# A transformer layer on one core: VectorE reordered in attention, and a new start

**Profile.** The page is one execution under the profiler, slowest core; times in us unless marked ns, Lnnn a source line. Parts: engine busy times, 40 slices in busy tenths (PEclk is TensorE's granted clock), DMA queues, the critical chain, the costliest instruction groups (busy, mean ns, idle before and its releaser), DMA issues. The chain is left out here.

```text
span 960.0 us, 22415 instructions
## 1 busy us (share of the span) xinstructions
PE 835.3 (87%) x8374; PEld 687.9 (72%) x8374; DVE 743.4 (77%) x2048; ACT 573.2 (60%) x1774; POOL 419.3 (44%) x371
## 2 busy tenths in 40 slices
PE   4798999998899989998999899989998988499475
PEld 2677788777777777777777777777777867367264
DVE  3488778788988898889888988898889866467255
ACT  2277667765776577657765776577657671035333
POOL 3353434436643664366436543654365323226400
PEclk9899999999999999999999999999999999889689
DMA  8452040205110302040000000000010099684376
GB/s 306 129 160 67 2 93 9 67 2 129 29 67 2 104 8 67 2 101 8 13 2 22 6 13 2 21 7 2 1 21 7 2 296 225 172 234 120 142 270 233
DMA packets 53306, 75.93 MB, mean 79 GB/s; under 512 B 10787, under 2 KB 45715, under 8 KB 53072
## 3 DMA queue, kind: packets, MB, share of 16 engines
q1 hardware_dynamic: 40304, 63.53, 21.5%
q10 hardware_dynamic: 7088, 6.88, 3.3%
q0 software_dynamic: 5808, 4.09, 1.5%
HBM read 52.33 MB, written 34.66 MB: 91 GB/s over the span
## 5 line engine op out<-in xcount | busy, mean ns | idle before, releaser
L613 ACT ACTIVATE probs_t<-tb 128x512 f32<-128x512 f32 x256 | 139.5, 601 | 188.4 <-PE tb L1346 188.2
L663 ACT ACTIVATE probs<-sc,neg_max 128x256 f32<-128x256 f32 x512 | 238.2, 506 | 16.1 <-DVE neg_max L810 15.6
L525 POOL TENSOR_TENSOR rope_a<-rope_a,rope_b 128x512 f32<-128x512 f32 x80 | 103.6, 1295 | 290.3 <-DVE rope_b L798 289.6
L804 DVE TENSOR_REDUCE row_max<-sc 128x4 f32<-128x1024 f32 x128 | 154.9, 1210 | 33.9 <-PE sc L1334 33.7
L1346 PE MATMUL tb<-ident,probs 128*128 128x128 f32 x1024 | 138.4, 277 | 14.4 <-issue 13.2
L1346 PEld LDWEIGHTS tb<-ident,probs 128*128 128x128 f32 x1024 | 112.5, 141 | 25.8 <-issue 17.3
L1360 PE MATMUL tb<-probs_t,v 128*64 128x256 f32 x1024 | 124.6, 385 | 0.0
L663 ACT ACTIVATION_READ_ACCUMULATOR probs<-sc,neg_max 128x1 f32 x512 | 122.2, 239 | 0.0
L1383 PE MATMUL op<-wo,heads_t 128*128 128x256 f32 x512 | 121.2, 380 | 0.8 <-DVE heads_t L833 0.8
L1334 PE MATMUL sc<-k_t,q_t 32*128 32x256 f32 x3072 | 110.6, 289 | 0.0
L1309 PE MATMUL pj<-ht_hi,w_hi 128*128 128x256 f32 x320 | 99.8, 312 | 9.2 <-DVE rope_b L798 7.4
(11 more groups left out here) (201 smaller groups left out, 1518.8 us busy)
## 6 DMA issues: line engine op xcount, KB each, us to landing
expert_rows_out<-zero SPq DMA_DIRECT2D x8, 1536.0 KB, 6.6
w_gate_up<-in_w_gate_up SPq DMA_DIRECT2D x16, 768.0 KB, 10.7
gathered<-expert_rows_out SPq DMA_DIRECT2D x8, 1536.0 KB, 8.0
w_down<-in_w_down SPq DMA_DIRECT2D x16, 384.0 KB, 13.0
expert_rows_in<-zero SPq DMA_DIRECT2D x1, 3264.0 KB, 12.9
mod_b<-modulation ACTq DMA_DIRECT2D x8, 384.0 KB
rows<-expert_rows_in SPq DMA_DIRECT2D x13, 192.0 KB, 7.7
w_raw<-in_wqkv SPq DMA_DIRECT2D x8, 256.0 KB, 8.2
```

The costliest lines, as they stand in the source:

```text
L525: nc.gpsimd.tensor_tensor(rope_a[:, job.par], rope_a[:, job.par], rope_b[:, job.par], ALU.add).then_inc(roped, 1)
L613: nc.scalar.activation(dst, tb[bank][:, :], ACT.Copy).then_inc(drained[bank], 1)
L663: nc.scalar.activation(probs[:, par, i, h], sc[:, h, i], ACT.Exp, bias=neg_max[:, par, h, i:i + 1], accum_out=row_sum[:, par, h, i:i + 1]) ...
L804: nc.vector.tensor_reduce(row_max[:, par, heads], sc[:, heads], AX.X, ALU.max).then_inc(row_max_done, 1)
```

**Old kernel.**

- time, median of 3 runs: 961.85 us (961.16 to 962.04)
- profiled execution, its time and its span: 962.0 us, 960.0 us
- TensorE busy in the span: 835.3 us (87%)
- VectorE, ScalarE, GpSimd busy: 743.4, 573.2, 419.3 us
- stretch 66 to 156 us (batch 0), 90 us: TensorE, VectorE busy: 85.30, 67.08 us
- stretch 494 to 588 us (one batch), 94 us: TensorE, VectorE, ScalarE, GpSimd busy: 86.20, 82.61, 64.36, 47.85 us
- granted TensorE clock in that stretch: 1.00
- last stretch, 800 to 960 us: TensorE busy, granted clock: 113.39 us, 0.86

**Computes.**

```python
mod = (silu(c) @ wmod).reshape(8, 6, 1, -1)
sa, ca, ga, sb, cb, gb = (mod[:, j] for j in range(6))
h = layernorm(x) * (1 + ca) + sa
q, k, v = rope(h @ Wq + bq) * s, rope(h @ Wk + bk) * s, h @ Wv + bv
scores = where(abs(i - j) <= 128, q @ k.T, -1e9)     # per head
probs = softmax(concat([scores, sink]))[..., :-1]
x = x + ga * (concat_heads(probs @ v) @ Wo + bo)
h = layernorm(x) * (1 + cb) + sb
x = x + gb * (routed_experts(h) + shared_expert(h))
```

**Modification.** VectorE and its neighbours in a step: the negated maxima are made for two heads with one instruction (two before), the sink's arguments with one for four heads (four before). The inverse sums come before the heads' output, and `widen_inverse` comes first in ScalarE's step. Parts of the routing that stood between the rope products of a step stand behind them; `shared_out` comes earlier among them, and the sigmoid's gate moves from before the maxima of step 4 to the end of step 3. `route_match` is six fused instructions instead of three wide ones. GpSimd adds the residual ahead of the last six scatters.

The first norm's modulation: ScalarE applies scale and bias where it copies the turned norm out of PSUM (features are on partitions there), instead of two GpSimd instructions and a load of `mod_a` for each batch.

The start: `Q0` and `Q1` are projected into banks of the scores, the first two of the six vectors are computed first and the other four after the projections, and TensorE multiplies a tile of ones where it would wait.

```diff
...
+        def unit_bank(job):
+            return pj[:, :] if job.score_bank is None else sc[:, job.score_bank].rearrange("p i s -> p (i s)")
...
-            def norm_modulate(b):
...
             def ht_high(b):
                 await_unit(act, norm_unit(b))
-                nc.scalar.activation(ht_hi[:].rearrange("p k s -> p (k s)"), pj[:, :], ACT.Copy).then_inc(ht_hi_done, 1)
+                if b == 0:
+                    act.wait_ge(mod_step, MOD_FIRST)
+                for m in range(KM):
+                    nc.scalar.activation(ht_full[:, m], pj[:, m * S:(m + 1) * S], ACT.Identity, bias=mod_c[:, 0, b, m:m + 1],
+                                         scale=mod_c[:, 1, b, m:m + 1]).then_inc(pj_read, 2)
+                act.wait_ge(pj_read, 4 * norm_unit(b).pj + 4)
+                nc.scalar.activation(ht_hi[:], ht_full[:], ACT.Copy).then_inc(ht_hi_done, 1)
...
             def negate_maxima(n, s, par, pair):
                 dve.wait_ge(row_max_done, 2 * n + pair + 1)
-                for h in (2 * pair, 2 * pair + 1):
-                    nc.vector.tensor_scalar(neg_max[:, par, h], row_max[:, par, h], -1.0, k["neg_sink"][:, s, h:h + 1],
-                                            ALU.mult, ALU.min).then_inc(neg_max_done, 1)
+                heads = slice(2 * pair, 2 * pair + 2)
+                nc.vector.scalar_tensor_tensor(neg_max[:, par, :, heads], row_max[:, par, :, heads], -1.0,
+                                               k["neg_sink"][:, s:s + 1, heads].to_broadcast((P, NT, 2)),
+                                               ALU.mult, ALU.min).then_inc(neg_max_done, 1)
...
             def route_match(fb, i):
                 pick.ready()
-                pick(nc.vector.tensor_tensor(match[:], ..., ALU.is_equal))
-                pick(nc.vector.tensor_tensor(match[:], match[:], ..., ALU.mult))
-                pick(nc.vector.tensor_reduce(k["slot_weight"][...], match[:].unsqueeze(1), AX.X, ALU.add))
+                pick(*[nc.vector.scalar_tensor_tensor(match[:, j], key[:, i], ktop[:, i, j:j + 1], weight[:, i],
+                                                      ALU.is_equal, ALU.mult,
+                                                      accum_out=k["slot_weight"][:, fb * NT + i, j:j + 1]) for j in range(K)])
...
             def ffn_rest(b, l):
...
                 if l == 3:
+                    for part in range(4):
+                        route_groups(fb, part)
                     route_candidates(fb)
                 if l == 4:
+                    for part in range(4):
+                        route_experts(fb, part)
                     route_chosen(fb)
                 if l == 5:
-                    route_index(fb, 1)
-                    route_index(fb, 2)
+                    route_slots(fb, 0)
                     shared_out(fb)
+                    for part in range(1, 3):
+                        route_slots(fb, part)
+                    for part in range(3):
+                        route_index(fb, part)
                 if l == 6:
-                    route_weights(fb, 4)
+                    for part in range(5):
+                        route_weights(fb, part)
...
+                if l == 3:
+                    sigmoid_gate(fb)

             def step(n, b, l):                                  # VectorE
...
+                if n == 0:
+                    modulations()
+                if exists(n - 1):
+                    inverse_sums(n - 1, 1 - par)
                 if exists(n - 2):
                     heads_out(n - 2)
-                if exists(n - 1):
-                    inverse_sums(n - 1, 1 - par)
...
             def start():                                        # TensorE
+                pe.wait_ge(ones_set, 1)
+                first_idle_products(45)
                 pe.wait_ge(cond_step, 3)
                 pe.wait_ge(mod_in, 16)
...
+                modulation(range(2)).then_inc(mod_first, 1)
+                first_idle_products(50)
                 pe.wait_ge(ident_in, 16)
                 turn_norm(0)
+                first_idle_products(30)
                 for name in ("K0", "Q0", "Q1", "V0"):
                     project(0, units["start", name])
                 pe.wait_ge(mod_rest_in, 16)
...
+                modulation(range(2, 6)).then_inc(mod_done, 1)
...
```

More of the change, by code:

```diff
@@ L94, in __init__ @@
         self.rope, self.par = rope, None if rope is None else rope % 2
+        self.score_bank = None
 def plan():
@@ L110, in plan @@
         place("start", name, name)
+    for bank, name in enumerate(("Q0", "Q1")):
+        table["start", name].score_bank = bank
     for n in range(NG_ALL + AHEAD):
@@ L227, in sem @@
             return c.enter_context(nc.semaphore(name))
-        mod_a, h_norm, ht_hi, ht_lo, rope_a, rope_b = (k[n] for n in ("mod_a", "h_norm", "ht_hi", "ht_lo", "rope_a", "rope_b"))
+        ht_full, h_norm, ht_hi, ht_lo, rope_a, rope_b = (
+            k[n] for n in ("ht_full", "h_norm", "ht_hi", "ht_lo", "rope_a", "rope_b"))
         q_t = sb("q_t", [P, 2, 2, 2, S], F32R)
@@ L240, in attention @@
         more_expert_weights(nc, w, attention_end)
[L241 to L246, removed]
+        row_max = sb("row_max", [P, 2, NT, R])
+        neg_max = sb("neg_max", [P, 2, NT, R])
+        sink_arg = sb("sink_arg", [P, 2, NT, R])
+        sink_exp = sb("sink_exp", [P, 2, NT, R])
+        row_sum = sb("row_sum", [P, 2, NT, R])
+        inv_sum = sb("inv_sum", [P, 2, NT, R])
         gate_a = sb("gate_a", [P, 1, M])
@@ L309, in attention @@
         w_in = [sem(f"w_in{u}") for u in range(NU)]
[L310 to L313, removed]
+        const_in, zeroed, ones_set, cond_exp, cond_step, const_step = (
+            sem(n) for n in ("const_in", "zeroed", "ones_set", "cond_exp", "cond_step", "const_step"))
+        mod_first, mod_done, mod_step, mod_turned, mod_out = (
+            sem(n) for n in ("mod_first", "mod_done", "mod_step", "mod_turned", "mod_out"))
         w_hi_done, w_lo_done, stat_step = (sem(n) for n in ("w_hi_done", "w_lo_done", "stat_step"))
-        mod_a_in, mod_b_in, gate_a_in = sem("mod_a_in"), sem("mod_b_in"), sem("gate_a_in")
-        preset, h_scaled, h_mult, h_ready, ht_hi_done, ht_ready = (
-            sem(n) for n in ("preset", "h_scaled", "h_mult", "h_ready", "ht_hi_done", "ht_ready"))
+        mod_b_in, gate_a_in = sem("mod_b_in"), sem("gate_a_in")
+        preset, h_scaled, ht_hi_done, ht_ready = (
+            sem(n) for n in ("preset", "h_scaled", "ht_hi_done", "ht_ready"))
         proj_done, pj_read, roped, hi_done, lo_done = (
@@ L342, in rounds @@
             end()
+        MOD_FIRST, MOD_REST = 2, 7
         w_mod = k["wo"][:, 0:12].rearrange("p d m -> p (d m)").rearrange("p (k n) -> p k n", k=KM)
@@ L554, in step @@
                     norm2_modulate(pool, b - 1)
-                if 0 <= b < B - 1 and l == 3:
-                    norm_modulate(b + 1)
                 if second and second.kind == "K":
@@ L565, in step @@
                     scatter(b - 1, pairs[:3])
-                if ffn and l == 7:
-                    scatter(b - 1, pairs[6:9])
                 if now:
@@ L573, in step @@
                     scatter(b - 1, pairs[3:6])
-                if ffn and l == 7:
-                    scatter(b - 1, pairs[9:])
                 if 0 <= b < B - 1 and l == 7:
                     residual(pool, b)
+                if ffn and l == 7:
+                    scatter(b - 1, pairs[6:])
                 for u in splits(n):
@@ L581, in start @@
             def start():
+                nc.gpsimd.memset(k["ones_b"][:], 1.0).then_inc(ones_set, 1)
                 nc.gpsimd.memset(k["zero"][:], 0.0).then_inc(zeroed, 1)
@@ L660, in exps @@
             def exps(n, par, h):
-                act.wait_ge(neg_max_done, R * n + h + 1)
+                act.wait_ge(neg_max_done, 2 * n + h // 2 + 1)
                 for i in range(NT):
-                    nc.scalar.activation(probs[:, par, i, h], sc[:, h, i], ACT.Exp, bias=neg_max[:, par, h, i:i + 1],
-                                         accum_out=row_sum[:, par, h, i:i + 1]).then_inc(probs_done, 1)
+                    nc.scalar.activation(probs[:, par, i, h], sc[:, h, i], ACT.Exp, bias=neg_max[:, par, i, h:h + 1],
+                                         accum_out=row_sum[:, par, i, h:h + 1]).then_inc(probs_done, 1)
             def exp_sink(n, par):
-                act.wait_ge(sink_arg_done, R * (n + 1))
+                act.wait_ge(sink_arg_done, n + 1)
                 nc.scalar.activation(sink_exp[:, par], sink_arg[:, par], ACT.Exp).then_inc(sink_exp_done, 1)
@@ L697, in step @@
                 now = unit(n, "first")
+                if exists(n - 1):
+                    widen_inverse(n - 1, 1 - par)
                 if ffn and l == 1:
@@ L706, in step @@
                         turned_probs(n - 1, h)
-                    widen_inverse(n - 1, 1 - par)
-                if exists(n) and l != 0:
+                if exists(n):
                     exps(n, par, 0)
```

(116 more changed lines are left out.)

53 lines of the change are left out of this document (9 added, 44 removed).

**Outcome.** Change in run time: -4.6%.

The kernel after takes 917.55 us (median of 4 runs, 916.19 to 918.09), the kernel before, beside it, 961.94 us: the ratio is 0.9541, with a 95% interval of 0.9507 to 0.9574. That is 44.4 us, where 31 us were forecast.

The account below looks back on a forecast made before the run. TensorE was taken to bound the attention steps, with VectorE causing most of its idle time, and an all-engine chain the start. Start 9, steps 21 and matching 1 us sum to 31 us, so 931 us, range 914 to 947.

Parts of the forecast that it names:

- the start: Up to the first scores at 39.45 us, set by a chain through every engine: 9 us to be saved.
- the steps of seven batches: Attention steps in the 7 batches that carry routing: 3 us per batch counted of 5.4 us of waits, 21 us.
- the reorder: Attention steps: the new instruction order was to shorten all three TensorE waits, 5.4 us per batch.
- TensorE idle, VectorE to blame: Attention steps: TensorE, busy 86.2 of 94 us, could gain about 7.8 us per batch; VectorE causes most of it.
- three waits of TensorE: Per batch: 1.9 us for the shared expert's read, 1.8 for a held-up turn, 1.7 before turned tokens.
- The first batch, counted at nothing: Attention steps: savings were counted only in the 7 batches that carry routing, with no term for the first.
- Banks of their own for the first queries: Start: Q0 and Q1 in own banks remove about 5.5 us of the 1.85 us waits before each of three projections.
- The full clock: Start: the products of ones may bring the full clock to the first three projections, some 2 us.
- the third that moved: Start: a third of the 7.07 us of modulation products moves into time TensorE waited anyway, 2.4 us.
- The norm's move: Norm work taken off GpSimd, some added to ScalarE, which is busy only 64 of 94 us; counted at nothing.
- the matching: Experts at the end: they stay as they are but for a little in the matching, 1 us.
- The forecast of the other side: Packed routing held up by GpSimd, 1.2 us in five steps of seven batches: 42 us lost, 973 us; slower 0.04.

**Why the prediction was right in direction, and too small.**

**The main cause.** Making the negated maxima of two heads and the sink's arguments of four heads with one VectorE instruction each is the main cause. Put alone into the kernel before, these instructions bring 33.6 us of the 44.4; taken out of the kernel after, they cost 33.5 us, and the 64 attention steps then take 738.4 us against 737.3 before the change. The rest of the gain lies at the start, whose first scores come at 26.1 us instead of 39.5.

**The size, right in part by luck.** Of the 31 us forecast, 21 were for the steps of seven batches. The steps behind the first eight became 22.2 us shorter in the traces (647.3 to 625.1 us), so that size came out; but it was luck, because the cause that was named, the reorder, did not bring it. The forecast was too small elsewhere: the first eight steps, counted at nothing, gave 6.9 us, and the start gave 13.3 us where 9 were counted. The stretch behind the last scores gave 1.2 us where 1 was counted.

**TensorE idle, VectorE to blame.** That held: TensorE's busy time stayed (835.3 and 833.8 us, of which 9.8 us are now products of ones), and what went was mostly its waiting, from 124.7 to 82.5 us of the span.

**The step that failed: the waits were credited to the reorder, and the fused instructions got no term.** The prediction said that the reorder shortens three waits of TensorE, 5.4 us per batch together. It counted 8 us of VectorE's time per batch as lost, rightly (26.3 us in two batches became 10.2), but set that aside because VectorE is not the limit throughout, and took 3 us per batch from the waits. In truth the reorder brings nothing in the sum. With the routing put back between the rope products the kernel takes 918.2 us against 917.6. With the whole change but the maxima and the sink's arguments one head at a time, the steps take 738.4 us against 737.3 before. And with the fused instructions alone they take 702.3 us, with the whole change 708.2. VectorE works through its program in order, so what stands in every step ahead of the rope products and of the next heads' output delays what TensorE waits for, even if VectorE has idle time elsewhere. With the fused instructions alone TensorE's six longest waits in the steps fell from 52.8 to 21.0 us in sum, and the three that the prediction had named from 36.9 to 11.1 us. From instruction to instruction this was followed in one step only; for the others it is read from these waits.

**"The reorder shortens all three waits."** Two of three: those on the shared expert's read and before turned tokens are gone or nearly so. The wait for the bank that the heads' output frees was 13.2 us over the steps before the change, 3.2 us with the fused instructions alone, and is 21.7 us after the whole change. What the new order takes from one wait it gives to another: in one step of `l` = 1 that was compared, the heads' output starts 1.5 us later than with the fused instructions alone, 1.2 us of it because a chain of norm instructions ahead of it ends later.

**The first batch, counted at nothing.** It became 6.9 us shorter (90.0 to 83.1 us for eight steps), 4.3 of them in one step. There the chain of small norm instructions had run into GpSimd's instructions and been held up for 1.2 us at a time; with VectorE 0.8 us ahead in the step it ends before they start. With the maxima made one head at a time again that step is back at 13.9 us.

**The start, 9 us forecast, 13.3 us in the trace.** Banks of their own for the first queries were put at 5.5 us, and the three waits of 1.84 to 1.85 us are gone; with the queries back in the shared bank the first scores start at 31.4 us, 5.2 us later. The full clock was put at some 2 us and was the term that was mis-sized: not counting the waits between them, the four projections took 10.2 us and take 5.8, 4.4 us less, because a product takes 0.28 us in all of them (the level of 2.4 GHz), not 0.41 us in three of the four (1.2 GHz). That the ones bring this is not shown. Without them the first scores start at 27.2 us, with them at 25.9 to 27.6 us, and in one trace with them 15 products still take 0.41 us. The modulation products ahead of the first scores went from 7.07 to 3.63 us: 2.4 us for the third that moved, as counted, and 1.1 us because the others run faster. Up to 3.2 us of the 13.3 may be spread, since the old start had its first scores at 39.45 us in one kernel and, with two more projections at 0.28 us a product, at 36.24 us in another.

**The norm's move, counted at nothing, and the matching, at 1 us.** No run isolates the norm's move, so its worth stays open. The six fused instructions of the matching save nothing themselves: 11.5 us and 1.8 us for their accumulators in two batches, where the three wide ones took 11.9 us.

**The forecast of the other side.** Routing packed behind the rope products was to be held up by GpSimd. Hold-ups are there, but they were there before: in a step of `l` = 5 three of the routing's small instructions took 1.2 to 1.3 us before the change, two after it. The packed order costs nothing net as long as the shared expert's read is not behind it: with that read last the kernel takes 935.8 us.

**What to carry to other kernels.**

Fuse the small instructions that stand in every step ahead of what another engine waits for: about 1 us of an in-order engine's program in each of 64 steps was worth 33 us here, though that engine was not full. The Trainium skill, "Perfetto Trace Analysis", section "Optimizing Scalar/DVE Operations", says that grouping into larger operations can improve throughput if the engine is saturated; here it paid with VectorE busy 83.6 of 95.4 us. And test an order by putting it back whole: putting back one piece alone (the early read of the shared expert's output, which cost 18 us) made the order look worth what it was not.

**What was not expected of the hardware.**

After a wait of 1.95 us in a step of `l` = 1 of the kernel after, TensorE slowed down. Its timeline:

```profile
418.90 0.28 PE L1292 MATMUL pj<-ht_lo,w_hi 128*128 128x256 f32 x1
419.02 0.33 PE L1292 MATMUL pj<-ht_hi,w_hi 128*128 128x256 f32 x1
419.14 0.42 PE L1292 MATMUL pj<-ht_hi,w_lo 128*128 128x256 f32 x1
```

The windows of that stretch (busy us and counts of each engine, then the granted clock, DMA share, GB/s):

```profile
416.00:418.20 2.20, 0.26 (x4) 0.05 (x2) 2.06 (x8) 0.67 (x2) 0.58 (x1) 1.00 0.00 0
418.20:420.80 2.60, 2.60 (x16) 2.60 (x17) 2.57 (x3) 2.15 (x5) 1.50 (x2) 0.68 0.00 0
420.80:424.00 3.20, 3.20 (x17) 3.04 (x16) 3.13 (x10) 2.64 (x9) 1.32 (x2) 0.73 0.00 0
424.00:429.00 5.00, 5.00 (x36) 3.61 (x35) 3.00 (x13) 4.18 (x15) 2.27 (x3) 1.00 0.00 0
```

The products go from 0.28 to 0.42 us, so from the level of 2.4 GHz to that of 1.2, and back by 424 us; in the kernel before a wait of 1.8 us in the same step left the granted clock at 1.00. The length of the wait alone does not decide this. The kernel after has it in six batches, at 1.92 to 1.96 us; five times the products slow down and the step takes 15.5 us, once they stay at 0.28 us and it takes 14.7 us. With the routing put back between the rope products the same wait is 1.96 to 2.07 us in six batches, and the products stay at 0.28 us in all of them. And the granted clock misses some slow products: between 16.7 and 31 us of the kernel before the column says 1.00 while the products take 0.41 us.
